# Order of DMA loads, and matmuls that nobody reads, ahead of the first scores of a fused transformer kernel

## The chip, the cores and the metric

One Trainium2 chip, all 8 cores. A core takes one of four batches and writes every other 128-token chunk of the result; the cores do not talk to each other. The metric is the device time of the slowest core, in microseconds.

## What is computed

Float32, four batches of 1024 tokens, width 128. The part the change touches is the first attention (16 heads of 8):

```python
x = _layernorm(x + _L0_attn_ref(x, wq, bq, wk, bk, wv, bv, wo, bo))
x = _layernorm(x + _L0_ffn_ref(x, W1, b1, W2, b2))
x = _layernorm(x + _L1_attn_ref(x, W_Q, W_K, W_V, gn_weight, gn_bias))
x = _layernorm(x + _L1_ffn_ref(x, ...))
# _L0_attn_ref, b = 4, s = 1024, d = 128, h = 16, hd = 8
q, k = q * cos + rotate_half(q) * sin, k * cos + rotate_half(k) * sin
attn = softmax(einsum('bhqd,bhkd->bhqk', q, k) / sqrt(hd))
out = einsum('bhqk,bhkd->bhqd', attn, v)
```

## The kernel before

The attention runs in 8 units, each of 4 heads and 512 queries, with 32 steps a unit. For each unit TensorE first computes maximum tiles, from which VectorE takes the row maxima; their negatives are the shift, which TensorE turns, ScalarE copies, and the SyncE queue moves by four small DMAs into rows of `q` (`move_shift`). Then TensorE makes the unit's scores, ScalarE their exponentials, and TensorE multiplies these by the values, while maximum tiles of later units run beside them, 48 tiles ahead (`LEAD`). Ahead of the first scores, TensorE places rows of q and k, projects the values and makes the first 48 maximum tiles. The SyncE queue issues, in this order, the first unit's shift rows, the weights of the second attention, 35 loads of tables for later stages (`later`), the residual, and the second unit's shift rows. TensorE waits for a unit's shift rows before that unit's first score.

Of the kernel before, what the change touches and what calls it, by code (L numbers as in the profile page):

```python
# [18 lines left out]
P = 128  # L19
# [48 lines left out]
def attend(nc, io, inverse_rows, held):  # L68
# [12 lines left out]
    ALONE = (UNITS - 1) * STEPS - 8  # L81
    TAIL_BANKS, PROJECT_AT, TURN_FIRST_AT = 2, ALONE + GH, ALONE + 7 * GH
    PROBS = 12
    QUERY, KEY = 0, 1

    COPY_AT = (TURN_AT - LEAD) % STEPS
# [4 lines left out]
    PLACED += [(3, j) for j in range(GROUPS)]  # L91
    FIRST, BATCH_OF = 3, 2
    VALUES_AT, VALUE_READ_BEHIND = (3, 7, 11, 15, 23, 27, 31, 35), 10
    WARM_AT = (31, 35)

    MOVES = [(0, 0), (1, 0), (0, 1), (1, 1)] + [(t, side) for t in range(2, len(PLACED)) for side in range(2)]
    SCORE_HEADS, MAX_HEADS = (2, 0, 3, 1), (0, 2, 1, 3)
    with ExitStack() as ctx:
# [8 lines left out]
        out_ps = ctx.enter_context(nc.psum_tensor("b_out_ps", [P, N], F32))  # L107
        identf, attended = held["ident"], held["attended"]
# [101 lines left out]
        def score_bank(what, n):  # L210
            if what == "score" and n >= ALONE:
                return (n - ALONE) % (TAIL_BANKS + BANKS)
            return score_ring.index((what, n)) % BANKS
# [8 lines left out]
        @block.sync  # L222
        def _(sp):
            sp.dma_start(w[:, 2:4], io["w0"][:, 2:4]).then_inc(weights_loaded[KEY], 16)
            sp.dma_start(xt[:, 0], io["xT"][:, 0:N]).then_inc(x_loaded[0], 16)
            sp.dma_start(w[:, 0:2], io["w0"][:, 0:2]).then_inc(weights_loaded[QUERY], 16)
            sp.dma_start(xt[:, 1], io["xT"][:, N:2 * N]).then_inc(x_loaded[1], 16)
            for k in range(2):
                sp.dma_start(cos[:, k * N:(k + 1) * N], io["cos0"][:, k * N:(k + 1) * N]).then_inc(cos_loaded[k], 16)
                sp.dma_start(sin[:, k * N:(k + 1) * N], io["sin0"][:, k * N:(k + 1) * N]).then_inc(sin_loaded[k], 16)  # L230
            sp.dma_start(w[:, 4], io["w0"][:, 4]).then_inc(value_weights_loaded, 16)
            sp.dma_start(outs[:, 0], io["bv"]).then_inc(value_bias_loaded, 16)

            def move_shift(u):
                j, half = unit_at(u)

                sp.wait_ge(shift_copied, u + 1)
                for s in range(SHIFTS):
                    for h in range(2):
                        sp.dma_start(q[(1 - h) * ROWS // 2 + s::ROWS, pair_of(j, h), half * N:(half + 1) * N].bitcast(F32),  # L240
                                     shift_t[s * GH + 2 * h:s * GH + 2 * h + 2, u % 2]).then_inc(shift_loaded[u % 2], 16)

            def gather_sums(u):

                sp.wait_ge(out_read, u + 1)
                if u >= 2:
                    sp.wait_ge(inverted_ready, u - 1)
                sp.dma_start(by_token[:, u % 2], outs[HD::P // GH, u % 2]).then_inc(gathered[u % 2], 16)

            def spread_inverses(u):  # L250

                sp.wait_ge(inverted_ready, u + 1)
                if u >= 2:
                    sp.wait_ge(attended_ready, u - 1)
                sp.dma_start(inverse_rows[u % 2].rearrange("(p c) -> p c", p=P), inverted[:, u % 2]).then_inc(stored[u % 2], 16)
                sp.wait_ge(stored[u % 2], (u // 2 + 1) * 16)
                by_head = inverse_rows[u % 2].rearrange("(h o t) -> h o t", h=GH, o=1)
                sp.dma_start(inverses[:, u % 2], by_head.broadcast_to([GH, P // GH, N])).then_inc(inverses_loaded[u % 2], 16)

            move_shift(0)  # L260
            sp.dma_start(wqkv[:], io["wqkv"]).then_inc(w_loaded, 16)
            for table, source in later:
                sp.dma_start(table, source).then_inc(consts_loaded, 16)
            sp.dma_start(held["residual"][:], io["x"].rearrange("(t c p) d -> p t c d", c=CPT, p=P)).then_inc(consts_loaded, 16)
            move_shift(1)
            for u in range(1, UNITS):
                gather_sums(u - 1)
                spread_inverses(u - 1)
                if u + 1 < UNITS:
                    move_shift(u + 1)  # L270
            sp.wait_ge(consts_loaded, (len(later) + 1) * 16)
            for k in range(2):
                sp.wait_ge(shift_loaded[k], UNITS // 2 * SHIFTS * 2 * 16)
# [194 lines left out]
        def _(pe):  # L468
# [10 lines left out]
            def place_rows(t):  # L479

                i, j = PLACED[t]
                z = SIDES[i][0]
                pe.wait_ge(low_ready, i + 1)
                score_bank_free("place", t)
                for part, source in enumerate((high, low)):
                    last = nc.tensor.matmul(score_ps[:, score_bank("place", t)], place[:, z, part, j * P:(j + 1) * P], source[:, i],
                                            start=(part == 0), stop=(part == 1))
                last.then_inc(placed, 1)
# [10 lines left out]
            def keep_warm(bank):  # L499
                nc.tensor.matmul(score_ps[:, bank], outs[:, 1, 0:P], outs[:, 1], start=True, stop=True)  # L500

            def max_tile(m):
                u, qb, keys, at = tile_at(m)
                j, half = unit_at(u)
                if u == 0 and m % 8 == 0:
                    pe.wait_ge(place_read, (2, 4, moved(PLACED.index((2, 0))) - 1, moved(PLACED.index((2, 0))))[m // 8])
                elif m % STEPS == 0 and u <= GROUPS:
                    pe.wait_ge(place_read, ready_for(u) if u < GROUPS else len(MOVES))
                if m >= MAX_BANKS:
                    pe.wait_ge(max_read, (m - MAX_BANKS) // 2 + 1)  # L510
                else:
                    pe.wait_ge(angled, len(SIDES))
                hh = MAX_HEADS[at]
                first = half * N + qb * P
                nc.tensor.matmul(max_ps[:, m % MAX_BANKS], q[rows_of(hh), pair_of(j, hh), first:first + P],  # L515
                                 k_[rows_of(hh), pair_of(j, hh), keys * N:(keys + 1) * N], start=True, stop=True).then_inc(max_done, 1)
# [103 lines left out]
            pe.wait_ge(place_ready, 2 * TERMS)  # L620
            for t in range(FIRST):
                place_rows(t)
            more = FIRST
            for m in range(LEAD):
                beside(m)
                if m % 4 == 3:
                    for t in range(more, min(more + BATCH_OF, len(PLACED))):
                        place_rows(t)
                    more += BATCH_OF
                if m in VALUES_AT:  # L630
                    project_values(VALUES_AT.index(m))
                if m in WARM_AT:
                    if m == WARM_AT[0]:
                        score_bank_free("turn", 0)
                    keep_warm(score_bank("turn", 0))
            for u in range(UNITS):
                j, half = unit_at(u)
                pe.wait_ge(shift_loaded[u % 2], (u // 2 + 1) * SHIFTS * 2 * 16)
                for kb in range(CPB):
                    for at, h in enumerate(SCORE_HEADS):  # L640
                        n = u * STEPS + kb * GH + at
                        if at % 2:
                            beside(n + LEAD)
                        score_bank_free("score", n)
                        if n == 0:
                            pe.wait_ge(place_read, len(MOVES))
                        nc.tensor.matmul(scores_of(n), k_[rows_of(h), pair_of(j, h), kb * P:(kb + 1) * P],  # L647
                                         q[rows_of(h), pair_of(j, h), half * N:(half + 1) * N], start=True, stop=True).then_inc(scored, 1)
                        if at % 2 == 0:
                            beside(n + LEAD)  # L650
                        before = (u, kb - 1) if kb > 0 else (u - 1, CPB - 1)
                        if at % 2 and n >= GH:
                            if before[0] * STEPS + before[1] * GH < ALONE:
                                apply(*before, at // 2)
                            elif at == GH - 1:
                                apply(*before, 0)
                                if n - PROJECT_AT < CPT * GH:
                                    project_first((n - PROJECT_AT) // GH)
                                if n - TURN_FIRST_AT in range(GH):
                                    turn_first()  # L660
# [1003 lines left out]
```

## Time and profile before

| | |
|---|---|
| time, median of 3 | 396.1 us (395.3 to 397.08) |
| the profiled execution | 394.51 us, span of its slowest core 392.7 us |
| spans of the 8 cores | 388.5 to 392.7 us |
| busy, share of the span | PE 90%, VectorE 66%, ScalarE 63%, GpSimd 20% |
| mean granted TensorE clock by core | 0.927 to 0.950 |

The slowest core is core 0, whose page this is. A granted clock of 1.00 is the full speed of TensorE, 0.50 the lower of its two levels. A busy TensorE isn't TensorE at its peak: the same matmul is busy for longer at the lower clock.

### The profile page before, as it was taken

To read this page: it belongs to the slowest core of one execution; us is meant where nothing else is said; L and a number is where in the kernel's file an instruction comes from. 1 tells how busy PE (TensorE), PEld (TensorE's weight loads), DVE (VectorE), ACT (ScalarE), POOL (GpSimd) and SP (SyncE) were. 2 spreads that over 40 slices of the span, in tenths; PEclk is the share of its full clock that TensorE was granted. 3 is DMA by queue.
4 is the path that set the end of the run, shared out by engine and by line. 5 is a ranking of instruction groups with operands and counts; after the bars stand their busy time and mean duration, and the time that the engine had idled before them with its cause. 6 is when DMAs were issued, how large, how long until landed. Compare 5 with 4: busy or idle time off the path is not lost. (4 is left out here: it accounts for less than half of the span.)

```text
span 392.7 us, 6759 instructions; the slowest of 8 cores (388.5 to 392.7 us)
## 1 busy us (share of the span) xinstructions
PE 354.2 (90%) x2570; PEld 206.2 (53%) x2570; DVE 260.9 (66%) x458; ACT 247.9 (63%) x476; POOL 78.7 (20%) x103
## 2 busy tenths in 40 slices
PE   7698799699999999999999989799999999975880
PEld 2254343233333333333343376699999999963640
DVE  0979979699999999999504052645543655794436
ACT  1399168688888888888988624563446347633242
POOL 5311100000010406120102032632223241512000
PEclk9969869999999999999999999999999999995555
DMA  7100094200000000000000000000000000000000
GB/s 164 63 0 0 4 277 114 59 30 3 30 3 11 23 3 30 3 28 4 29 3 30 1 3 0 2 0 2 0 3 2 0 2 3 0 0 2 1 0 27
DMA packets 10552, 9.38 MB, mean 24 GB/s; under 512 B 4920, under 2 KB 7640, under 8 KB 10392
## 3 DMA queue, kind: packets, MB, share of 16 engines
q1 hardware_dynamic: 10232, 8.89, 8.2%
q8 instruction: 20, 0.33, 0.4%
q14 instruction: 12, 0.10, 0.1%
q10 hardware_dynamic: 288, 0.07, 0.1%
HBM read 8.45 MB, written 0.32 MB: 22 GB/s over the span
## 5 line engine op out<-in xcount | busy, mean ns | idle before, releaser
L446 DVE TENSOR_REDUCE b_half_max<-b_max_ps 128x2 f32<-128x1024 f32 x128 | 150.9, 1217 | 16.1 <-PE b_max_ps L515 16.0
L386 ACT ACTIVATE b_early<-b_score_ps 128x512 f32<-128x512 f32 x240 | 130.3, 599 | 29.3 <-PE b_score_ps L647 20.6
L647 PE MATMUL b_score_ps<-b_q,b_k 64*128 64x512 f32 x240 | 88.8, 456 | 2.9 <-DMA b_q<-b_shift_t 2.9
L515 PE MATMUL b_max_ps<-b_k,b_q 64*128 64x512 f32 x256 | 84.9, 475 | 4.6 <-DVE b_half_max L446 3.5
L567 PE MATMUL b_out_ps<-b_early,b_v 128*9 128x256 f32 (+1 forms) x888 | 76.9, 418 | 1.3 <-ACT b_outs L356 1.3
L647 PEld LDWEIGHTS b_score_ps<-b_q,b_k 64*128 64x128 f32 x240 | 37.4, 190 | 56.0 <-ACT b_early L386 43.8
L515 PEld LDWEIGHTS b_max_ps<-b_k,b_q 64*128 64x128 f32 x256 | 34.8, 192 | 14.5 <-DVE b_half_max L446 10.0
L291 POOL TENSOR_TENSOR held_attended<-b_outs,a_xt 128x512 f32<-128x512 f32 x7 | 8.9, 1276 | 133.1 <-DMA a_xt<-inverse_rows 133.1
L567 PEld LDWEIGHTS b_out_ps<-b_early,b_v 128*9 128x9 f32 x888 | 13.2, 88 | 41.6 <-issue 21.8
L998 ACT ACTIVATE d_qkv<-d_ps 128x256 f32<-128x256 f32 x32 | 12.0, 383 | 32.2 <-DVE d_by_sin L1074 32.2
L1164 DVE SCALAR_TENSOR_TENSOR d_state<-d_state,held_keep,d_ps 128x512 f32<-128x512 f32 x14 | 10.5, 748 | 30.7 <-PE d_ps L1248 29.7
L955 POOL TENSOR_TENSOR d_rotated<-d_by_cos,d_by_sin 128x256 f32<-128x256 f32 x16 | 11.6, 726 | 52.8 <-DVE d_by_sin L1074 52.8
L1183 PE MATMUL d_ps<-held_w_high,held_xt_high 128*128 128x512 f32 x48 | 20.8, 433 | 0.0
L1073 DVE TENSOR_TENSOR d_by_cos<-d_ps,held_cos 128x256 f32<-128x256 f32 x32 | 13.5, 421 | 10.9 <-PE d_ps L1183 10.8
L1001 ACT ACTIVATE d_qkv<-d_rotated 128x512 f32<-128x512 f32 x16 | 10.1, 633 | 15.9 <-POOL d_rotated L956 15.9
L1183 PE MATMUL d_ps<-held_w_low,held_xt_high 128*128 128x512 f32 x48 | 18.9, 394 | 0.0
L1183 PE MATMUL d_ps<-held_w_high,held_xt_low 128*128 128x512 f32 x48 | 18.9, 394 | 0.0
L1193 PE MATMUL d_ps<-held_ident,d_qkv 128*128 128x128 f32 x128 | 16.6, 273 | 1.7 <-ACT d_qkv L1001 1.7
L1006 ACT ACTIVATE d_qkt<-d_ps 128x512 f32<-128x512 f32 x32 | 17.5, 612 | 0.0
L1203 PE MATMUL d_ps<-d_qkt 128*128 128x128 f32 x128 | 15.7, 276 | 1.0 <-ACT d_qkt L1006 1.0
L1193 PEld LDWEIGHTS d_ps<-held_ident,d_qkv 128*128 128x128 f32 x128 | 14.6, 141 | 3.3 <-issue 2.1
L1236 PEld LDWEIGHTS d_out_ps<-d_qkv,d_am 128*128 128x128 f32 x128 | 15.4, 192 | 0.6
(206 smaller groups left out, 511.6 us busy)
## 6 DMA issues: line engine op xcount, KB each, us to landing
a_xt<-inverse_rows SPq DMA_DIRECT2D x7, 256.0 KB
held_wqkv<-in_wqkv SPq DMA_DIRECT2D x1, 1536.0 KB, 8.8
a_xt<-in_xT SPq DMA_DIRECT2D x2, 256.0 KB, 4.6
b_early<-in_cos SPq DMA_DIRECT2D x2, 256.0 KB, 7.6
b_early<-in_sin SPq DMA_DIRECT2D x2, 256.0 KB, 7.8
b_q<-b_shift_t SPq DMA_DIRECT2D x32, 4.0 KB
held_w<-in_w SPq DMA_DIRECT2D x2, 256.0 KB, 8.3
held_residual<-in_x SPq DMA_DIRECT2D x1, 512.0 KB, 3.9
```

Source lines behind the costliest of these rows:

```text
L386: nc.scalar.activation(probs[:, n % PROBS], scores_of(n), ACT.Exp, scale=float(1.0 / np.sqrt(np.float32(HD)))).then_inc(probs_ready, 1)
L446: nc.vector.tensor_reduce(half_max[:, u % 2, qb, keys, at - 1:at + 1], max_ps[:, bank - 1:bank + 1], AX.X, ALU.max).then_inc(max_read, 1)
L515: nc.tensor.matmul(max_ps[:, m % MAX_BANKS], q[rows_of(hh), pair_of(j, hh), first:first + P], k_[rows_of(hh), pair_of(j, hh), keys * N:(ke ...
L567: done = nc.tensor.matmul(out_ps[32 * h:32 * h + VW, columns], v[:, kb, unit_at(u)[0] * GH + h], probs[:, n % PROBS, columns], start=(kb = ...
L647: nc.tensor.matmul(scores_of(n), k_[rows_of(h), pair_of(j, h), kb * P:(kb + 1) * P], q[rows_of(h), pair_of(j, h), half * N:(half + 1) * N] ...
L998: nc.scalar.activation(qkv[:, z, k, heads(half), ROPE_DIM:], bank("qk"[z], half)[:, :, ROPE_DIM:], ACT.Silu).then_inc(passed_by[z], 1)
L1006: nc.scalar.activation(qkt[:, z, heads(half)], bank(("fq", "fk")[z], half), ACT.Copy).then_inc(flip_read[z], 1)
L1073: nc.vector.tensor_tensor(by_cos[:, z, heads(half)], src, angles[0], ALU.mult)
L1183: last = nc.tensor.matmul(bank(kind, half).rearrange("p h v -> p (h v)"), x[:, k], w[:, "qkv".index(kind), half * N:(half + 1) * N], start ...
L1193: last = nc.tensor.transpose(bank(("fq", "fk")[z], half)[:, h], qkv[:, z, k, half * HB + h], ident[:])
L1203: last = nc.tensor.matmul(bank("a", half)[:, h % HB], qkt[:, 0, h], qkt[:, 1, h], start=True, stop=True)
L1236: prod = nc.tensor.matmul(out_ps[:, 0:P], am[:, h], qkv[:, 2, k, h], start=(c == 0 and h == 0), stop=(h == RHEADS - 1))
```

## The change

The loads of `later` are issued in two parts: the first 8, then the second unit's shift rows, then the other 27 (fifteen in the short name of the change; the slice of the list leaves 27) and the residual. And TensorE gets matmuls of the identity with itself, whose result nobody reads: 6 after the first three placed rows, and 2 after each of the maximum tiles 41, 43, 45 and 47. They write 128 columns of the bank that the values and the outputs use at other times.

```diff
+    BEFORE_SECOND = 8
-    WARM_AT = (31, 35)
+    WARM_AT, FILL_AT = (31, 35), (41, 43, 45, 47)
@@ block.sync
             move_shift(0)
             sp.dma_start(wqkv[:], io["wqkv"]).then_inc(w_loaded, 16)
-            for table, source in later:
+            for table, source in later[:BEFORE_SECOND]:
+                sp.dma_start(table, source).then_inc(consts_loaded, 16)
+            move_shift(1)
+            for table, source in later[BEFORE_SECOND:]:
                 sp.dma_start(table, source).then_inc(consts_loaded, 16)
             sp.dma_start(held["residual"][:], ...).then_inc(consts_loaded, 16)
-            move_shift(1)
@@ block.tensor
+            def fill(count):
+                for _ in range(count):
+                    nc.tensor.matmul(out_ps[:, 0:P], identf[:], identf[:], start=True, stop=True)
...
             for t in range(FIRST):
                 place_rows(t)
+            pe.wait_ge(ident_loaded, 16)
+            fill(6)
             more = FIRST
             for m in range(LEAD):
                 beside(m)
...
+                if m in FILL_AT:
+                    pe.wait_ge(value_read, 2)
+                    fill(2)
```

## Rows read from the trace of the kernel before

**Rows 1.** What TensorE waited for, 0 to 80 us: total, times, longest; last row core 1
```profile
PE b_max_ps L515 <- DVE b_half_max L446: 3.5, 7, 0.6
PE b_score_ps L647 <- DMA b_q<-b_shift_t: 2.9, 1, 2.9
...
PE b_score_ps L647 <- DMA b_q<-b_shift_t: 0.3, 1, 0.3
```

**Rows 2.** Windows, core 0: busy by engine, granted clock, DMA share, GB/s
```profile
52.00:56.00 4.00, 4.00 (x17) 1.45 (x17) 2.23 (x2) 1.96 (x5) 0.00 (x0) 0.50 0.92 259
```

**Rows 3.** Timeline, core 0: start, duration, instruction, idle time before it
```profile
18.91 1.03 PE L515 MATMUL b_max_ps<-b_k,b_q 64*128 64x512 f32 x4 [0.77 <-DVE b_early L417]
...
56.25 2.36 DVE L446 TENSOR_REDUCE b_half_max<-b_max_ps 128x2 f32<-128x1024 f32 x2 [2.02 <-PE b_max_ps L515]
...
66.09 0.59 ACT L363 ACTIVATE b_shift_t<-b_score_ps 8x512 f32<-8x512 f32 x1
...
70.92 2.11 SPq L240 DMA_DIRECT2D b_q<-b_shift_t  x4
```

## The prediction

> Two places of the first 80 us matter. On the slowest core TensorE stops for 2.9 us ahead of the second unit's scores, for the DMA of its shift rows [rows 1]. Those four DMAs are issued only at 70.92 us, behind 35 tables and the residual, though ScalarE had copied the shift by 66.7 us [rows 3]. VectorE and ScalarE stand still with TensorE, so the stop is in the path of every engine. Issued at 66.7 us, with the same 4.1 us from first issue to the restart at 75.05 us, the rows land at 70.8 us, ahead of the 72.1 us at which TensorE asks for them. The whole 2.9 us goes on this core; a core that waits only 0.3 us [rows 1] gains little here, but it is not the one that sets the time. The 28 loads behind end near 85 us and push the gathering of the first sums back some 7 us, which nobody waits for until much later.
>
> The second place is the clock. From 46 us on, where TensorE waits for VectorE between pairs of maximum tiles (3.5 us in all [rows 1]), it falls to 0.50 and stays there to about 57 us [rows 2]. VectorE then idles 2.0 us for maximum tiles [rows 3], and ScalarE as much. The eight fill matmuls fit into gaps of 0.4 to 0.6 us and should hold the clock, at least in part: 1.3 of the 2.0 us.
>
> The first six fills cost: the gap there is 0.77 us [rows 3], six take about 1.4 us, so 0.6 us is lost, partly returned on cores whose clock falls after 19 us (on this one VectorE idles 1.5 us at 22.3 us). Net 0.2 us lost.
>
> Sum: 396.1 - 2.9 - 1.3 + 0.2 = 392.1 us.
>
> The strongest way to the other side: the fills do not hold the clock and themselves run at half of it, so that the six early ones delay everything by 2 us and the later eight by 1.5 us, which with the other core's 0.3 us gain gives 398 us.
>
> I predict 392.1 us, range 390.0 to 394.6. Faster by over 0.5%: 0.84; within 0.5%: 0.13; slower: 0.03.

## The result, and the profile after

The changed kernel takes 402.29 us (median of 5 runs, 401.49 to 403.94) against 396.88 us: 1.0153 times as long, 95% interval 1.0124 to 1.0183. In the profiled execution the slowest core spans 399.7 us; before, it was 392.7 us. Times are medians of all runs, but ratios and their intervals are of the undisturbed runs alone, so a ratio is not quite the quotient of the two medians, and one experiment with only two undisturbed runs of four is given by these two times.

The two losses that the change aims at, the wait for the shift rows and the lower clock, are gone. What TensorE waited for, 44 to 120 us, on the slowest core (core 1) of the changed kernel no longer has the shift rows of [rows 1], but a new wait of 9.2 us, the longest of the four in this row:

```profile
PE b_max_ps L522 <- DVE b_half_max L449: 10.2, 4, 9.2
```

Windows of that core (span of the window, busy time of TensorE, its weight loads, VectorE, ScalarE and GpSimd, granted clock, DMA share, GB/s). The clock stays at 1.00 where [rows 2] has 0.50, and falls to 0.50 at another place:

```profile
44.00:48.00 4.00, 3.42 (x20) 2.15 (x20) 4.00 (x5) 0.00 (x0) 0.00 (x0) 1.00 0.01 4
...
52.00:56.00 4.00, 4.00 (x33) 1.50 (x36) 3.80 (x4) 3.04 (x7) 0.00 (x0) 1.00 0.82 236
...
76.00:80.00 4.00, 1.96 (x21) 0.60 (x13) 0.03 (x1) 2.32 (x5) 0.00 (x0) 1.00 0.11 11
80.00:90.00 10.00, 2.83 (x15) 1.13 (x15) 3.59 (x4) 0.60 (x1) 0.00 (x0) 0.50 0.28 60
90.00:100.00 10.00, 10.00 (x80) 3.24 (x76) 7.67 (x9) 7.20 (x14) 1.28 (x1) 0.81 0.07 25
```

The timeline of the same core (start, duration, instruction, idle time before it) tells who stands behind whom. The SyncE queue:

```profile
64.35 2.10 SPq L241 DMA_DIRECT2D b_q<-b_shift_t  x4
66.49 0.46 SPq L267 DMA_DIRECT2D held_sin<-in_sin  x1
66.99 0.43 SPq L267 DMA_DIRECT2D held_mask<-in_mask  x1
...
80.42 0.42 SPq L267 DMA_DIRECT2D held_mean<-in_mean  x1
80.88 0.43 SPq L268 DMA_DIRECT2D held_residual<-in_x  x1
81.36 0.64 SPq L249 DMA_DIRECT2D b_by_token<-b_outs  x1
```

and ScalarE, VectorE and TensorE:

```profile
72.41 0.60 ACT L359 ACTIVATE b_outs<-b_out_ps 128x512 f32<-128x512 f32 x1
...
74.81 1.23 DVE L449 TENSOR_REDUCE b_half_max<-b_max_ps 128x2 f32<-128x1024 f32 x1 [0.70 <-PE b_max_ps L522]
...
85.78 0.25 DVE L442 RECIPROCAL b_inverted<-b_by_token 128x16 f32<-128x16 f32 x1 [9.75 <-DMA b_by_token<-b_outs]
...
87.17 0.80 PE L522 MATMUL b_max_ps<-b_k,b_q 64*128 64x512 f32 x2 [9.21 <-DVE b_half_max L449]
```

The first unit's outputs are ready at 73.0 us (72.41 + 0.60). The sums of exponentials that they are to be divided by are gathered by an 8 KB DMA that is issued only at 81.36 us, since 27 tables and the residual stand ahead of it, 14.9 us of issues, mostly 0.47 us apart. VectorE's reciprocal of these sums (`invert(0)`) stands in its program at maximum tile 88; as maximum tiles run 48 steps ahead of the scores, that is eight steps into the second unit. VectorE waits 9.75 us there, takes no more maxima, and TensorE finds no free bank for maximum tiles. All eight cores show this wait, between 8.8 and 10.9 us. The kernel before, at the same place on its slowest core:

```profile
78.40 0.59 SPq L248 DMA_DIRECT2D b_by_token<-b_outs  x1
...
80.17 1.23 DVE L446 TENSOR_REDUCE b_half_max<-b_max_ps 128x2 f32<-128x1024 f32 x1 [0.71 <-PE b_max_ps L515]
81.32 0.24 DVE L439 RECIPROCAL b_inverted<-b_by_token 128x16 f32<-128x16 f32 x1
```

The last maximum ahead of the reciprocal comes 5.4 us earlier after the change (74.81 against 80.17), the reciprocal itself 4.5 us later (85.78 against 81.32), and the third unit's shift rows are issued 7.0 us later (97.71 against 90.75). The other 2.5 us go with the lower clock: behind the stop, outputs (L574) follow each other every 2.12 us at 0.50 and every 1.21 us at 1.00.

```profile
90.44 1.04 PE L574 MATMUL b_out_ps<-b_early,b_v 128*9 128x256 f32 x8
92.56 1.04 PE L574 MATMUL b_out_ps<-b_early,b_v 128*9 128x256 f32 x8
94.27 0.62 PE L574 MATMUL b_out_ps<-b_early,b_v 128*9 128x256 f32 x8
95.48 0.62 PE L574 MATMUL b_out_ps<-b_early,b_v 128*9 128x256 f32 x8
```

The spans differ by the same 7.0 us (these are the slowest cores of two executions, core 0 and core 1; the medians differ by 5.4 us). The cores of the kernel before lie far apart at this place, so the mean of all eight is the better measure: the last maximum comes 4.0 us earlier, the reciprocal 5.7 us later, the third unit's shift rows 7.6 us later, and the span is 7.9 us longer.

### The profile page after: what moved, and what is told of

It is laid out like the page before. It is cut to its first block and busy times, and to the rows that moved or that the text cites. A ratio compares the mean times of both kernels' runs of the same rounds, so it can differ in the third digit from the quotient of the medians.

```text
span 399.5 us, 6815 instructions; the slowest of 8 cores (396.8 to 399.7 us)
## 1 busy us (share of the span) xinstructions
PE 357.0 (89%) x2598; PEld 208.1 (52%) x2598; DVE 260.4 (65%) x458; ACT 247.5 (62%) x476; POOL 78.6 (20%) x103
## 5 line engine op out<-in xcount | busy, mean ns | idle before, releaser
L522 PE MATMUL b_max_ps<-b_k,b_q 64*128 64x512 f32 x256 | 82.6, 457 | 12.4 <-DVE b_half_max L449 12.2
L574 PE MATMUL b_out_ps<-b_early,b_v 128*9 128x256 f32 (+1 forms) x888 | 76.9, 418 | 1.3 <-ACT b_outs L359 1.3
L522 PEld LDWEIGHTS b_max_ps<-b_k,b_q 64*128 64x128 f32 x256 | 33.7, 186 | 20.8 <-DVE b_half_max L449 17.4
L574 PEld LDWEIGHTS b_out_ps<-b_early,b_v 128*9 128x9 f32 x888 | 13.2, 88 | 41.9 <-issue 21.8
L1085 DVE TENSOR_TENSOR d_by_cos<-d_ps,held_cos 128x256 f32<-128x256 f32 x32 | 13.4, 420 | 10.9 <-PE d_ps L1195 10.8
L442 DVE RECIPROCAL b_inverted<-b_by_token 128x16 f32<-128x16 f32 x7 | 1.7, 245 | 24.4 <-DMA b_by_token<-b_outs 24.4
```

What stands on the lines that cost most here:

```text
L574: done = nc.tensor.matmul(out_ps[32 * h:32 * h + VW, columns], v[:, kb, unit_at(u)[0] * GH + h], probs[:, n % PROBS, columns], start=(kb = ...
L1085: nc.vector.tensor_tensor(by_cos[:, z, heads(half)], src, angles[0], ALU.mult)
```

## The experiments

### 15 tables behind the shift rows instead of 27

```diff
-    BEFORE_SECOND = 8
+    BEFORE_SECOND = 20
```

> The changed kernel with 20 tables ahead of the second unit's shift rows instead of 8, so that 15 tables and the residual stand behind them. Theory A (the stop is the gathering of the first unit's sums, issued behind the 27 tables and the residual at 0.47 us each, while VectorE's reciprocal of them stands in its program ahead of further maximum tiles): 16 loads take 7.5 us, the gather is issued near 74 us instead of 81.4 us and lands near 77 us, VectorE waits about 1 us instead of 9.8 us, and 5.3 us of earlier progress at the second unit's start are kept: 391 to 393 us. Theory B (the fill matmuls or the clock behind them cost the time): fills and clock are unchanged up to 76 us, so 400 us or more.

Measured: 396.1 us, against 395.63 us of the kernel before (ratio 1.0016, 1.0000 to 1.0032). Theory B is out; A's size was missed by 3 us or more. On the slowest core the shift rows went out at 66.13 us and some table issues took longer, so that the gather was issued at 77.64 us, not 74 us:

```profile
69.89 4.04 SPq L267 DMA_DIRECT2D held_cb<-in_cb  x6
...
77.64 0.64 SPq L249 DMA_DIRECT2D b_by_token<-b_outs  x1
...
81.36 0.25 DVE L442 RECIPROCAL b_inverted<-b_by_token 128x16 f32<-128x16 f32 x1 [3.55 <-DMA b_by_token<-b_outs]
```

VectorE's wait fell from 9.75 to 3.55 us, by 6.2 us, and the median from 402.3 to 396.1 us, by 6.2 us; by the ratios to the kernel before it is 5.4 us ((1.0153 - 1.0016) x 396.9).

### The gather ahead of the last 14 tables

```diff
-            for table, source in later[BEFORE_SECOND:]:
+            for table, source in later[BEFORE_SECOND:21]:
+                sp.dma_start(table, source).then_inc(consts_loaded, 16)
+            gather_sums(0)
+            for table, source in later[21:]:
...
-                gather_sums(u - 1)
+                if u > 1:
+                    gather_sums(u - 1)
```

> The changed kernel with the first unit's sums gathered behind 13 of the 27 later tables; the other 14 and the residual follow the gather. Theory A (issue order): all loads still lie behind the shift rows, but the gather is issued at its own readiness near 73 us and lands near 76 us; VectorE's wait of 9.8 us falls to under 0.5 us, the time is 391 to 392.5 us. Theory C (the transfers of the late tables and of the residual slow the gather: 4.4 us from issue to the reciprocal against 2.9 us before) would leave only 1.5 us of the loss to explain and gives about 400 us here; Theory B (fills, clock) gives 400 us or more.

Measured: 392.81 and 394.81 us, too few for an interval. On the slowest core the gather is issued at 72.35 us and VectorE does not wait for it at all; two other cores wait 0.3 us. Theories B and C had 400 us here and are out, as far as two runs go. Both times lie above the range expected, by 0.3 and 2.3 us: the queue is now late with the next thing that is waited for, the third unit's shift rows. Of the slowest core, the SyncE timeline, then TensorE's waits:

```profile
72.35 0.63 SPq L249 DMA_DIRECT2D b_by_token<-b_outs  x1
...
80.39 0.43 SPq L271 DMA_DIRECT2D held_residual<-in_x  x1
80.86 0.58 SPq L256 DMA_DIRECT2D inverse_rows<-b_inverted  x1
85.63 0.59 SPq L259 DMA_DIRECT2D a_xt<-inverse_rows  x1
86.26 2.14 SPq L241 DMA_DIRECT2D b_q<-b_shift_t  x4
```

```profile
PE b_score_ps L663 <- DMA b_q<-b_shift_t: 2.4, 1, 2.4
```

### The fill matmuls alone

The DMA order is that of the kernel before.

```diff
-            for table, source in later[:BEFORE_SECOND]:
-                sp.dma_start(table, source).then_inc(consts_loaded, 16)
-            move_shift(1)
-            for table, source in later[BEFORE_SECOND:]:
+            for table, source in later:
                 sp.dma_start(table, source).then_inc(consts_loaded, 16)
             sp.dma_start(held["residual"][:], ...).then_inc(consts_loaded, 16)
+            move_shift(1)
```

> The kernel before with the 14 fill matmuls alone, DMA order as before. Theory A: the clock stays at 1.00 from 44 to 60 us and scores come about 2.4 us earlier, but the shift rows of the second unit stay behind the 36 loads and are issued at 70.3 to 70.9 us; the wait ahead of the second unit's scores grows from 2.9 to about 4.7 us and takes the gain back: 395.5 to 397 us, unchanged. Theory B (the fills cost the 5.4 us): 400 us or more.

Measured: 396.29 us against 395.63 us (ratio 1.0001, 0.9981 to 1.0021): no difference, as theory A has it. The clock is 1.00 from 44 to 60 us, and the shift rows are still issued at 70.93 us; TensorE waits 3.3 us for them on the slowest core (not the 4.7 us expected; this core had waited 2.9 us for its input at the start, and had less lead to lose). Core 3, 0.1 us shorter, had not waited at the start and waits 4.7 us here. The rows are of core 5, the slowest, the last of core 3:

```profile
PE b_score_ps L657 <- DMA b_q<-b_shift_t: 3.3, 1, 3.3
PE b_max_ps L477 <- DMA a_xt<-in_xT: 2.9, 1, 2.9
...
PE b_score_ps L657 <- DMA b_q<-b_shift_t: 4.7, 1, 4.7
```

### The DMA order alone

```diff
-            pe.wait_ge(ident_loaded, 16)
-            fill(6)
...
-                if m in FILL_AT:
-                    pe.wait_ge(value_read, 2)
-                    fill(2)
```

> The changed kernel without the fill matmuls: DMA order alone. Theory A: the wait for the shift rows is gone, but the gather is issued 17 us behind the copied shift as in the changed kernel, here near 83.7 us, its reciprocal starts near 88 us, VectorE waits about 9.5 us: 403 to 406 us, that is some 2 us slower than the whole change. Theory B (fills cost): 391 to 394 us.

Measured: 403.33 us (ratio 1.0193, 1.0171 to 1.0214). The DMA order by itself makes the whole loss. The fills take 1.0 us off it by the medians, with intervals that overlap; without them VectorE reaches its last maximum ahead of the reciprocal 1.1 us later on the slowest core (75.94 against 74.81 us), and 1.8 us later in the mean of the eight cores. The gather is issued at 83.40 us; VectorE on the slowest core:

```profile
75.94 1.23 DVE L449 TENSOR_REDUCE b_half_max<-b_max_ps 128x2 f32<-128x1024 f32 x1 [0.70 <-PE b_max_ps L522]
87.72 0.25 DVE L442 RECIPROCAL b_inverted<-b_by_token 128x16 f32<-128x16 f32 x1 [10.55 <-DMA b_by_token<-b_outs]
```

### The reciprocal later in VectorE's program

```diff
-                if m % STEPS == INVERT_AT and u >= 2:
+                if m % STEPS == INVERT_AT and u >= 3:
                     invert(u - 2)
+                if m == 2 * STEPS + INVERT_AT + 15:
+                    invert(0)
```

> The changed kernel with its DMA order and its fill matmuls untouched; only the first unit's reciprocal stands later in VectorE's program, behind 7 or 8 more maxima (about 8.5 us of them) instead of ahead of them. Theory A (VectorE's in-order wait for the late gather stops the maxima, and through them TensorE): the gather is still issued near 81 us, but VectorE's wait of 9.8 us and TensorE's stop of 9.2 us nearly vanish, and the clock does not fall behind it. The third unit's shift rows may be issued late, behind the inverses, and cost TensorE up to 3 us. 391 to 396 us. Theory D (what costs is the late queue itself, its loads and transfers, wherever the reciprocal stands): about 402 us, unchanged.

Measured: 395.74 us (ratio 0.9997, 0.9981 to 1.0013). With the late gather left as it is, issued at 82.37 us, the loss of 1.53% is gone ((1.0153 - 0.9997) x 396.9 = 6.2 us by the ratios): theory D is out. VectorE no longer waits for the gather, and TensorE goes on:

```profile
85.44 1.23 DVE L449 TENSOR_REDUCE b_half_max<-b_max_ps 128x2 f32<-128x1024 f32 x1 [0.53 <-PE b_max_ps L524]
86.59 0.24 DVE L442 RECIPROCAL b_inverted<-b_by_token 128x16 f32<-128x16 f32 x1
```

What stands in the way of a gain now is the third unit's shift rows, issued at 88.90 us behind the late inverses; TensorE waits 3.6 us for them and then runs at a mean clock of 0.57 from 92 to 100 us.

### The gather on time, and less behind it

20 tables ahead of the second unit's shift rows, 8 behind them, the gather, then 7 tables and the residual.

```diff
-    BEFORE_SECOND = 8
+    BEFORE_SECOND = 20
...
+            for table, source in later[BEFORE_SECOND:28]:
+                sp.dma_start(table, source).then_inc(consts_loaded, 16)
+            gather_sums(0)
+            for table, source in later[28:]:
```

> The changed kernel with 20 tables ahead of the second unit's shift rows, 8 behind them, then the gather of the first unit's sums, then the last 7 tables and the residual. Theory A: no DMA that an engine waits for stands behind loads any more: the gather is issued at 72 to 73 us, neither VectorE's reciprocal nor TensorE's first scores of the third unit wait over 0.5 us (with the gather behind 13 of 27 tables the latter waited 2.4 us), 389.5 to 392.5 us. If the 6.2 us regained by going from 27 to 15 tables behind the shift rows came from something other than the gather's place, 395 to 396 us, as there.

Measured: 389.7 us against 395.74 us (ratio 0.9845, 0.9816 to 0.9875). On no core does VectorE wait for the gather or TensorE for shift rows. All that is left between 44 and 120 us of TensorE's waits for maxima is

```profile
PE b_max_ps L526 <- DVE b_half_max L453: 0.9, 2, 0.6
```

and the granted clock is 1.00 from 76 to 120 us, of which the first 10 us are shown:

```profile
76.00:86.00 10.00, 10.00 (x90) 3.73 (x91) 9.24 (x12) 8.58 (x16) 0.00 (x0) 1.00 0.28 70
```

## Why the prediction was wrong

The main cause of the measured outcome: moving 27 loads behind the second unit's shift rows put them and the residual ahead of the gather, the small DMA that collects the first unit's sums of exponentials. That DMA was issued at 81.36 us, 8.4 us after its data were ready, and VectorE, whose reciprocal of the sums stands ahead of further maxima in its program, waited 9.75 us for it; through VectorE, TensorE stood still for 9.2 us. As changed, the kernel took 402.29 us; before, 396.88 us. With nothing altered but the gather put between the 13th and the 14th of the 27 loads, two runs took 392.81 and 394.81 us. With 20 loads ahead of the second unit's shift rows, 8 between them and the gather and the rest behind it, the kernel took 389.7 us against 395.74 us of the kernel before beside it.

- **TensorE's stop for the second unit's shift rows, 2.9 us on the slowest core, would go: right.** It is gone on every core of every kernel with the rows issued early.
- **The fill matmuls would hold the clock for 1.3 us and cost 0.2 us: right in kind, roughly right in size.** The granted clock is 1.00 from 44 to 60 us where it had fallen to 0.50. With the DMA order alone the kernel took 403.33 us, with the fills as well 402.29 us, though the two intervals overlap; VectorE came to the same maximum 1.1 us earlier with them on the slowest core, 1.8 us in the mean of all eight. The 3.5 us of waits between maximum tiles that the prediction counts are those of the whole stretch from 0 to 80 us: the four from 45 us on come to 2.0 us. The fills without the DMA order left the time unchanged (396.29 against 395.63 us), because the shift rows then arrive as late as before.
- **The sum, 4.0 us gained.** In the mean of the eight cores VectorE reached the last maximum ahead of the reciprocal 4.0 us earlier, just what the terms of the sum come to. The cores differ too much for that to be more than rough agreement: the two slowest, one of each execution, give 5.4 us. With the gather out of the way, 20 loads ahead of the shift rows and the fills in, the gain was 6.0 us (395.74 - 389.7), more than was forecast.
- **"Pushes the gathering of the first sums back some 7 us, which nobody waits for until much later": this step failed.** It put the wait at nothing, and the wait was 9.75 us. The delay itself was in the right order: the loads were to end near 85 us and ended at 81.3 us, which put the gather 3.0 us later than before (81.36 against 78.40) and 8.4 us behind its data. What was misplaced is its consumer. GpSimd's multiplication by the inverses, which comes only at 93.25 us in the changed kernel, can wait, but VectorE's reciprocal stands between it and the gather. That is written for maximum tile 88, late in the third unit's tiles, but the maximum tiles run 48 steps ahead of the scores, so it is reached eight steps into the second unit, at 76.0 us. Already before the change the gather was issued at 78.40 us for a reciprocal at 81.32 us. A gather with no large load right ahead of it took 1.9 us to the reciprocal that waited for it (with the gather between the loads, below), so of these 2.9 us some 1.0 us was slack. With that reciprocal put 15 tiles later and the gather as late as in the changed kernel, the time was 395.74 us, 0.9997 of the kernel before in place of 1.0153: 6.2 us hang on this one place in the program. The Trainium skill, PSUM — Partial Sum Buffer, section "Engine vs sequencer instructions", says that the queues of ScalarE, VectorE and GpSimd are strict FIFO. The trace agrees for VectorE: the next maximum starts at 85.95 us, behind the reciprocal, though its tile had been computed since 77.0 us.
- **The second price of the stop.** This term was not in the sum at all. While TensorE stood still its granted clock fell to 0.50, and it was 0.50 from about 80 to 93 us and 1.00 again only from 94 us on. A group of outputs then came every 2.12 us and not every 1.21 us, and a reciprocal 4.5 us late became the third unit's shift rows 7.0 us late.
- **The way in which it could end slower, at a chance of 0.03,** was named as fills that do not hold the clock and cost time. The fills gained; with the same fills, 27 tables behind the shift rows gave 402.3 us and 15 gave 396.1 us. Nor does that sum come out: 396.1 + 2.0 + 1.5 - 0.3 is 399.3 us, not 398 us.

In sum, in profiled spans of the slowest core: 5.4 us gained ahead of the reciprocal, about 9.9 us lost at it (5.4 + 4.5), 2.5 us lost at the lower clock behind it, 7.0 us lost in all. In the mean of the eight cores: 4.0 us gained, 9.7 us lost, 1.9 us lost, 7.6 us in all.

## What to carry to other kernels

A DMA moved ahead in a queue moves everything between its old and its new place behind it. List every DMA that follows in that queue, and for each the first instruction of any engine that waits for it, even if its result is not needed for long. VectorE paid for the wait at the place in its program where the reciprocal stands, 9.75 us, and nothing on the slowest core when the reciprocal stood 15 tiles later. Where an engine runs ahead of the others (here 48 steps), translate a position in its program into time before you call a consumer late. And split a long run of loads about each of the small transfers, so that both are issued when their data are ready.

## What the runs showed of the hardware that was not expected

- Issuing is a cost by itself. 28 loads occupied the SyncE queue from 66.49 to 81.36 us, though most of them are small (26 of the 27 tables have 64 KB or less) and the DMA engines were on average busy for 0.24 of that time, 0.53 at most (68 to 72 us). The Trainium skill, DMA: Bandwidth & Descriptors, section "Issuing engines are not separate DMA queues", calls the time to initiate a DMA usually small relative to the DMA itself. For one table the trace agrees: mostly 0.47 us from issue to issue, against 1.9 to 2.7 us from issue to landing. But the landings overlap and the issues stand one behind the other, and 28 of them make 14.9 us.
- A small DMA behind a large load also lands later. The store of the inverses (8 KB) let the next DMA go 1.4 us after its issue before the change (81.59 to 83.03 us), but 4.8 us when it was issued right behind the 512 KB residual (80.86 to 85.63 us). The gather right behind the residual took 4.4 us from issue to reciprocal with 27 tables ahead of them and 3.7 us with 15; behind 13 tables and ahead of the residual it took 1.9 us on a core where VectorE waited for it (core 4, below). That points at the residual rather than at the tables, but no kernel here moves the residual alone.

```profile
74.09 0.63 SPq L249 DMA_DIRECT2D b_by_token<-b_outs  x1
...
76.01 0.25 DVE L446 RECIPROCAL b_inverted<-b_by_token 128x16 f32<-128x16 f32 x1 [0.27 <-DMA b_by_token<-b_outs]
```
- With the fill matmuls the granted clock did not fall between 44 and 60 us. In the changed kernel the mean clock of 46 to 56 us is 1.00 on all eight cores; in the one before it lies between 0.50 and 0.69.
